# Value products of the second attention from four products of two batches each

## Chip, cores and metric

The kernel runs on one core of a Trainium2 chip. The metric is the device time of one execution in microseconds (us), from runs on the chip.

## What is computed

A cross attention with causal and key masks, then a transformer layer with rotary embedding and a mixture of eight experts (two per token), over 64 batches of 64 tokens with 128 features, in 16 heads of 8. The part that matters here is the second attention's values:

```python
v = (x @ Wv + bv).reshape(bsz, seq, H, HD).transpose(0, 2, 1, 3)
...
attn = jax.nn.softmax(scores, axis=-1)
ao = jnp.einsum('bhqk,bhkd->bhqd', attn, v)
```

Here x is the normalised input of the layer; the bias `bv` is folded into the output's bias.

## The kernel before

The work runs in three stages: the first attention (phase x, up to about 215 us of the profile), the second attention (phase f, up to about 450 us), and the experts. Both attentions run the same frame, over eight groups (`GROUPS`) of eight batches (`NB`), each group 512 tokens, or four tiles of 128 tokens (`TILES`).

For each batch, TensorE (`pe_phase`) issues in this order: the values of three batches back (`pe_values`, L370: eight products of the transposed probabilities with the value tensor, with 18 columns each), the scores of the next batch (`pe_scores`, L344), and the transposes of the probabilities of the last batch (`pe_transpose`, L355). ScalarE (`act_phase`) makes the exponentials (`act_exp`, L446) and copies the transposed probabilities out of PSUM (`act_pt`, L451). VectorE (`dve_phase`) takes the row maxima (L487), subtracts them (L493) and, every second batch, divides by the row sums (`dve_heads`). Once a group, TensorE turns the heads (`pe_outT`, L381) and projects them (`pe_project`, L391).

The order on each engine is written out by hand. Between these steps each engine runs a step of the preparation for a group ahead: `prepare_ahead` takes the steps 0 to 7 in turn, one per batch, so that step 3 comes with batch 0, step 5 with batch 2 and step 1 with batch 6. The preparation of phase f is in `f_pe_prepare`, `f_act_prepare`, `f_dve_prepare` and, on GpSimd, `pool_f_prepare`. Its first two rounds (groups 0 and 1 of phase f) run at the end of phase x. Its steps are:

- step 0 and 1: VectorE normalises the rows (`normed`, L529); TensorE turns them into `bank_a` (L705); ScalarE copies them to `normedT2` (L753). The copy writes each batch's 64 columns twice, side by side, so the tensor is [128, 8 batches, 2, 64].
- steps 2 to 4: the products for keys and queries, two of 512 columns each, into `bank_a` and `bank_b` (L725, L726), taken up by VectorE (L795), GpSimd (L935) and ScalarE (L762).
- step 5: the values. For each of the eight batches one product (L732) with the doubled 128 columns of `normedT2` as the stationary operand: each batch's 64 tokens come out on both halves of the 128 partitions. Four batches go to `bank_a`, four to `bank_b`, with one signal (`pf.v_ps`) for each bank. ScalarE copies them (L769) into the value tensor `v`, where the lower half of the partitions serves one half of the heads (u = 0) and the upper half the other (u = 1): for each bank two copies, one per u, each from partitions 64u to 64u+63 to the same partitions, and one signal (`pf.v`) for each bank. In ScalarE's queue the copies stand between the split of the queries (`q_hi`, L762) and the two halves of the queries by parity (L542), and after them comes the exponential of the next batch.

Before the turn of the heads, the projection and the turn for the gate (`gate_turn`, L835) TensorE waits in `f_banks_free` until the value copies have emptied the banks. From the third group on, ScalarE also scales the residual (`f_act_renorm`, L827) ahead of step 5, and TensorE turns rows for the gate (L835) and multiplies them (L842). `split_hi` (L872) on ScalarE and `split_lo` (L878) on VectorE split the experts' weights W1, one expert per group.

Of the kernel before, what the change touches and what calls it, by code (L numbers as in the profile page):

```python
# [25 lines left out]
B, S, D = 64, 64, 128  # L26
# [196 lines left out]
def build(nc, a, out, phases=3):  # L223
    ctx = ExitStack()
    with ctx:
# [133 lines left out]
        def pe_values(pe, p, n, b, par, g):  # L359

            if b == 0:
                pe.wait_ge(p.v, p.v_steps * (g + 1))
            pe.wait_ge(p.pt_sb, n + 1)
            if b % 2 == 0:
                hold(pe, p.heads, n // 2 - 1 if isinstance(n, int) else g * TILES + (b // 2) - 1)
            bb = b % 2
            o = av_bank[(b // 2) % 2][S * bb:S * (bb + 1), 0:H * VW].rearrange("p (t u j w) -> p t j u w", t=STACKS, u=2, j=2)
            for T in range(STACKS):
                for j in range(2):
                    ins = nc.tensor.matmul(o[:, T, j, :, :], pt_sb[b % 2][:, T * P + j * S:T * P + (j + 1) * S],  # L370
                                           v[par][:, b * STACKS + T, j, :, :], start=True, stop=True)
            ins.then_inc(p.av, 1)

        def pe_outT(pe, p, g, par):
# [270 lines left out]

        px.act_gate_copy = px.pe_gate_turn = px.pe_gate = px.act_gate = px.dve_gate = lambda eng, g, b: None
        px.dve_top_left = lambda dve: None

        pf = phase("f")
        pf.k_stack = k_stack["f"]  # L650
        pf.prepared = True
        pf.pe_prepare_after = pf.act_prepare_after = pf.dve_prepare_after = None
        pf.q_reads, pf.v_steps = 6, 2
        pf.k_ps = sem("f_k_ps")
        pf.k_rot = sem("f_k_rot")
        pf.k_sum = sem("f_k_sum")
# [18 lines left out]
        gain1 = sba("gain1", [P, D])  # L675
        shift1 = sba("shift1", [P, D])
        bias_f = sba("bias_f", [P, D])
        normedT2 = sba("normedT2", [P, NB, 2, S])
        turned = {k: [sba(f"turned_{k}{i}", [P, NB, S]) for i in range(2)] for k in ("q", "k")}
        summed = sba("summed", [P, TILES, D])  # L680
        renormed = sba("renormed", [P, TILES, D])
# [11 lines left out]


        def f_banks_free(pe, g):
            hold(pe, pf.v, 2 * min(g + 3, GROUPS) if isinstance(g, int) else (g + 3) * 2)
        pf.pe_setup = lambda pe: None
        pf.pe_bank_a_free = pf.pe_bank_b_free = f_banks_free
        pf.normed_free = pf.bias_added

        def f_pe_prepare(pe, g, par, step):
            if step in (1, None):
                pe.wait_ge(pf.normed, g + 1)
                for i in range(TILES):
                    ins = nc.tensor.transpose(bank_a[:, i * P:(i + 1) * P], normed[:, i, :], ident[:, :])  # L705
                ins.then_inc(pf.normedT_ps, 1)
            if first(g) and step == 2:

                pe.wait_ge(px.residual, GROUPS - 1)
                pe.wait_ge(f_weights, 16 * len(f_loads))  # L710
                pe.wait_ge(setup["f_out"], 1)
                nc.tensor.matmul(bank_b[:, 0:D], bv_wide[:, :], w_qkv["o"][:, :], start=True, stop=False)
                nc.tensor.matmul(bank_b[:, 0:D], ones_row[:, :], bo_f[:, :], start=False, stop=True).then_inc(setup["f_ps"], 1)
                pe.wait_ge(setup["f_out"], 1)
            for at, plain, turn, done, before in ((2, "k", "kr", pf.k_ps, None), (3, "q", "qr", pf.q_ps, pf.k_rot)):
                if step in (at, None):
                    if before is None:
                        pe.wait_ge(pf.normedT, g + 1)
                        hold(pe, pf.residual, g - 1)
                        if first(g):  # L720
                            pe.wait_ge(setup["f_out"], 2)
                    else:
                        pe.wait_ge(before, g + 1)
                    x = normedT2[:, :, 0, :]
                    nc.tensor.matmul(bank_a[:, :], w_qkv[plain][:, :], x, start=True, stop=True)  # L725
                    nc.tensor.matmul(bank_b[:, :], w_qkv[turn][:, :], x, start=True, stop=True).then_inc(done, 1)  # L726
            if step in (5, None):
                pe.wait_ge(pf.q_rot, g + 1)
                for half, bk in enumerate((bank_a, bank_b)):
                    for i in range(NB // 2):  # L730
                        bb = half * NB // 2 + i
                        ins = nc.tensor.matmul(bk[:, i * D:(i + 1) * D], normedT2[:, bb, :, :].rearrange("p u t -> p (u t)"),  # L732
                                               w_qkv["v"][:, :], start=True, stop=True)
                    ins.then_inc(pf.v_ps, 1)

        def value_views(t, half, u):
            n = NB * STACKS // 2
            return t[S * u:S * (u + 1), half * n:(half + 1) * n, :, u, 0:HD]

        def value_ps(half, u):  # L740
            return ((bank_a, bank_b)[half][S * u:S * (u + 1), :]
                    .rearrange("p (n u j w) -> p n u j w", u=2, j=2, w=HD)[:, :, u, :, :])

        def f_act_prepare(act, g, par, step):
            if first(g) and step == 4:
                for i in range(2):
                    act.wait_ge(px.k_in[i], 16 * K_READS * GROUPS // 2)
                    act.wait_ge(px.q_in[i], 16 * px.q_reads * GROUPS // 2)
                act.wait_ge(px.av, NB * (GROUPS - 1))
            if step == 1:  # L750
                act.wait_ge(pf.normedT_ps, g + 1)
                hold(act, pf.v_ps, g * 2)
                nc.scalar.activation(normedT2[:, :, :, :], bank_a[:, :].rearrange("p (b t) -> p b t", t=S)  # L753
                                     .unsqueeze(2).broadcast_to([P, NB, 2, S]), ACT.Copy).then_inc(pf.normedT, 1)
            for at, k, total, dst, done in ((4, "k", pf.k_sum, k_hi, pf.k_hi), (5, "q", pf.q_sum, q_hi, pf.q_hi)):
                if step == at:
                    act.wait_ge(total, g + 1)
                    if k == "k":
                        sent(act, pf.k_in, K_READS, g, par)
                    else:  # L760
                        hold(act, pf.qj, 2 * g)
                    nc.scalar.activation(dst[:, :], turned[k][0][:, :, :].rearrange("p b t -> p (b t)"),  # L762
                                         ACT.Copy).then_inc(done, 1)
            if step == 5:
                hold(act, pf.av, NB * (g - 1))
                for half in range(2):
                    act.wait_ge(pf.v_ps, 2 * g + half + 1)
                    for u in range(2):
                        ins = nc.scalar.activation(value_views(v[par], half, u), value_ps(half, u), ACT.Copy)  # L769
                    ins.then_inc(pf.v, 1)  # L770
                act_by_parity(act, pf, g, par)

        def f_dve_prepare(dve, g, par, step):
# [1153 lines left out]
```

## Time and profile before

| | |
|---|---|
| three timed runs | 717.31, 730.53, 730.73 us (median 730.53) |
| the profiled execution's own time | 721.68 us |
| its span, first to last instruction | 719.5 us |
| its mean granted clock of TensorE | 0.87 of full speed |
| busy: TensorE, VectorE, ScalarE, GpSimd | 79%, 67%, 50%, 43% |
| L370, values of the batches (TensorE) | 149.2 us |
| L732, value products (TensorE) | 15.7 us |
| L769, value copies (ScalarE) | 12.7 us |
| L753, copy of the turned rows (ScalarE) | 8.2 us |

The profile describes one execution. Times are in microseconds from the first instruction unless marked ns. PE is TensorE's matmul stream, DVE is VectorE, ACT ScalarE, POOL GpSimd. A product in 32-bit floats appears as two matmul records. A granted clock of 1.00 is 2.4 GHz and 0.50 is 1.2 GHz. Matmuls are pipelined, so that rows can overlap a little.

### The profile page before, as it was taken

How to read it: one execution, taken by the hardware profiler on the slowest of the kernel's cores; microseconds unless marked ns; L12 is line 12 of the kernel's file. 1: busy time of each engine (PE TensorE's matmuls, PEld its weight loads, DVE VectorE, ACT ScalarE, POOL GpSimd, SP SyncE). 2: the span in 40 equal slices, each digit the busy share in tenths (PEclk: the TensorE clock that was granted, in tenths of full speed). 3: DMA queues.
4: the chain of work that ended last, by engine and by line, in shares of the span. 5: the costliest groups of instructions: out<-in, count | busy, mean ns of one | idle time of the engine just before them, and what ended most of it. 6: DMA issues, size and time to landing. Idle time of an engine off the chain costs nothing. (4 is left out here: it accounts for less than half of the span.)

```text
span 719.5 us, 19340 instructions
## 1 busy us (share of the span) xinstructions
PE 567.9 (79%) x5814; PEld 459.6 (64%) x5815; DVE 482.9 (67%) x1422; ACT 361.3 (50%) x836; POOL 309.1 (43%) x338
## 2 busy tenths in 40 slices
PE   3769999999997999999999995017878888889500
PEld 1737778777685777778778884006667777777400
DVE  6568889888775688999998632843443444455387
ACT  2036766666472566577567532005554555555224
POOL 7240222221212125334532213377776777655574
PEclk9569999999997799999999555558998999999855
DMA  7577665554030542452345010022222222211154
GB/s 147 87 176 126 109 112 91 91 89 69 2 68 9 96 74 48 74 96 58 62 75 97 13 56 0 19 72 72 76 72 76 74 78 73 70 52 47 54 163 141
DMA packets 63025, 55.07 MB, mean 77 GB/s; under 512 B 12936, under 2 KB 51405, under 8 KB 62951
## 3 DMA queue, kind: packets, MB, share of 16 engines
q1 hardware_dynamic: 54088, 42.98, 31.6%
q0 software_dynamic: 4640, 9.07, 3.6%
q10 hardware_dynamic: 4224, 2.10, 1.0%
q8 instruction: 40, 0.66, 0.4%
q14 instruction: 33, 0.27, 0.2%
HBM read 23.82 MB, written 11.67 MB: 49 GB/s over the span
## 5 line engine op out<-in xcount | busy, mean ns | idle before, releaser
L370 PEld LDWEIGHTS bank<-v,pt_sb 128*64 128x64 f32 x2048 | 136.5, 145 | 34.1 <-issue 26.9
L370 PE MATMUL bank<-v,pt_sb 128*64 128x18 f32 x2048 | 149.2, 217 | 0.1
L446 ACT ACTIVATE probs<-shifted 128x512 f32<-128x512 f32 x128 | 80.2, 626 | 83.2 <-DVE shifted L493 82.6
L451 ACT ACTIVATE pt_sb<-bank 128x512 f32<-128x512 f32 x128 | 75.3, 588 | 44.5 <-PE bank L355 44.2
L487 DVE TENSOR_REDUCE row_max<-bank 128x8 f32<-128x512 f32 x128 | 87.0, 680 | 8.7 <-PE bank L344 8.6
L493 DVE TENSOR_TENSOR shifted<-bank,row_max 128x512 f32<-128x512 f32 x128 | 88.5, 692 | 4.8
L355 PE MATMUL bank<-ident,probs 128*128 128x128 f32 x512 | 86.3, 294 | 5.9 <-ACT probs L446 5.9
L1808 POOL DMA_INDIRECT y_rows<-y_out,dest x72 | 71.3, 990 | 43.8 <-DVE y_out L1725 27.9
L1566 PE MATMUL bank<-xe_hi,w_hi 128*128 128x128 f16 x288 | 67.0, 233 | 27.3 <-DVE xe_lo L1604 18.8
L1576 PE MATMUL bank<-w,hidden 128*128 x576 | 85.3, 293 | 0.9 <-DVE y_biased L1604 0.9
L1517 ACT ACTIVATE hidden<-bank,b 128x128 f32<-128x128 f32 x288 | 82.2, 368 | 2.5 <-PE bank L1566 1.0
L1508 ACT ACTIVATE xe_hi<-bank 128x128 f16<-128x128 f32 x72 | 19.9, 277 | 116.2 <-PE bank L1558 116.2
L1576 PEld LDWEIGHTS bank<-w,hidden 128*128 128x128 f32 x576 | 72.2, 197 | 6.4 <-issue 1.2
L1787 POOL DMA_INDIRECT sent_rows<-rows_out,slots_out x64 | 63.7, 995 | 27.7 <-issue 12.8
L1566 PE MATMUL bank<-xe_lo,w_hi 128*128 128x128 f16 x288 | 64.8, 225 | 0.0
L1566 PE MATMUL bank<-xe_hi,w_lo 128*128 128x128 f16 x288 | 64.6, 225 | 0.0
L355 PEld LDWEIGHTS bank<-ident,probs 128*128 128x128 f32 x512 | 57.5, 148 | 7.7 <-ACT probs L446 7.6
L1566 PEld LDWEIGHTS bank<-xe_hi,w_hi 128*128 x288 | 28.2, 98 | 49.8 <-issue 34.0
L1604 DVE TENSOR_TENSOR xe_lo<-bank,xe_hi 128x128 f16<-128x128 f32 x72 | 20.9, 290 | 43.1 <-ACT xe_hi L1508 40.2
L561 POOL TENSOR_TENSOR var_eps<-mean_var,power_row 128x4 f32<-128x4 f32 x16 | 3.2, 202 | 102.5 <-DVE mean_var L523 102.5
L1716 DVE COPY weight<-xr 128x1 f32<-128x1 f32 x72 | 10.9, 151 | 47.7 <-DMA y_rows<-y_out,dest 47.2
L1151 POOL COPY v<-w 64x512 f32<-64x512 f32 x16 | 10.4, 650 | 70.7 <-PE bank L370 68.5
(218 smaller groups left out, 1060.7 us busy)
## 6 DMA issues: line engine op xcount, KB each, us to landing
q_stack<-qj_hi SPq DMA_DIRECT2D x64, 128.0 KB, 4.6
xr<-sent_rows SPq DMA_DIRECT2D x72, 65.0 KB
w<-in_ctx SPq DMA_DIRECT2D x16, 256.0 KB, 4.2
q_stack<-qj_lo SPq DMA_DIRECT2D x32, 128.0 KB, 4.6
w<-in_W SPq DMA_DIRECT2D x16, 256.0 KB, 6.0
y_in<-y_rows SPq DMA_DIRECT2D x8, 512.0 KB, 3.7
xa<-in_x SPq DMA_DIRECT2D x8, 256.0 KB, 4.0
b<-in_ctxT SPq DMA_DIRECT2D x8, 256.0 KB, 5.0
```

The source lines that it names most:

```text
L355: ins = nc.tensor.transpose(pt_bank[b % 2][:, T * P:(T + 1) * P], probs[b % 2][:, 2 * T:2 * T + 2, :], ident[:, :])
L370: ins = nc.tensor.matmul(o[:, T, j, :, :], pt_sb[b % 2][:, T * P + j * S:T * P + (j + 1) * S], v[par][:, b * STACKS + T, j, :, :], start=T ...
L446: nc.scalar.activation(probs[b % 2][:, :, :], shifted[b % 2][:, :, :], ACT.Exp).then_inc(p.exp, 1)
L451: nc.scalar.activation(pt_sb[b % 2][:, :], pt_bank[b % 2][:, :], ACT.Copy).then_inc(p.pt_sb, 1)
L487: nc.vector.tensor_reduce(row_max[:, b % 2, :], score_bank[b % 2][:, :].rearrange("p (k t) -> p k t", t=S), axis=AX.X, op=ALU.max).then_in ...
L493: nc.vector.tensor_tensor(shifted[b % 2][:, :, :], score_bank[b % 2][:, :].rearrange("p (k t) -> p k t", t=S), row_max[:, b % 2, :].unsque ...
L1517: ins = nc.scalar.activation(hidden[q % 2][:, c * P:(c + 1) * P], h_bank[q % 2][:, c * P:(c + 1) * P], ACT.Gelu, bias=b1[:, :].rearrange(" ...
L1566: ins = nc.tensor.matmul(h_bank[q % 2][:, c * P:(c + 1) * P], w[:, :].rearrange("p (e f) -> p e f", e=E)[:, bass.ds(e, 1), c * P:(c + 1) * ...
L1576: ins = nc.tensor.matmul(y_bank[q % 2][:, 0:D], hidden[q % 2][:, c * P:(c + 1) * P], w2[:, :].rearrange("p (e f) -> p e f", e=E)[:, bass.d ...
L1604: return nc.vector.tensor_tensor(o, x, y, op)
L1787: pool.indirect_dma_start(sent_rows, bass.IndirectOffsetOnAxis(ap=slots_out[par][:, k:k + 1], axis=0), rows_out[par][:, k // TOP, k % TOP, ...
L1808: pool.indirect_dma_start(y_rows, bass.IndirectOffsetOnAxis(ap=dest[q % XBUF][:, :], axis=0), y_out[q % XBUF][:, :], None, bounds_check=NO ...
```

## The change

`normedT2` holds each column once, [128, 512], and ScalarE's copy writes 512 columns instead of 1,024. The value products are four instead of eight: each takes a tile of 128 tokens, which is two batches, as its stationary operand and writes into `bank_a` alone; the even batch comes out on partitions 0 to 63 and the odd batch on 64 to 127. There is one signal for all four. ScalarE makes four copies as before, now for each parity of the batch (`odd`) and each half of the heads (u): from partitions 64 odd and up to partitions 64 u and up. Where odd and u differ, the copy goes to the other half of the partitions. The value tensor holds the even batches first and then the odd ones, and `value_slot` gives a batch's place to `pe_values`. The one signal `pf.v` comes after the last copy, and the counts in the waits are adapted.

```diff
-                                           v[par][:, b * STACKS + T, j, :, :], start=True, stop=True)
+                                           v[par][:, p.value_slot(b) * STACKS + T, j, :, :], start=True, stop=True)
...
-        pf.q_reads, pf.v_steps = 6, 2
+        pf.q_reads, pf.v_steps = 6, 1
...
-        normedT2 = sba("normedT2", [P, NB, 2, S])
+        normedT2 = sba("normedT2", [P, TOK])
...
-            hold(pe, pf.v, 2 * min(g + 3, GROUPS) if isinstance(g, int) else (g + 3) * 2)
+            hold(pe, pf.v, min(g + 3, GROUPS) if isinstance(g, int) else g + 3)
...
+        pf.value_slot = lambda b: (b % 2) * TILES + b // 2
...
             if step in (5, None):
                 pe.wait_ge(pf.q_rot, g + 1)
-                for half, bk in enumerate((bank_a, bank_b)):
-                    for i in range(NB // 2):
-                        bb = half * NB // 2 + i
-                        ins = nc.tensor.matmul(bk[:, i * D:(i + 1) * D], normedT2[:, bb, :, :].rearrange("p u t -> p (u t)"),
-                                               w_qkv["v"][:, :], start=True, stop=True)
-                    ins.then_inc(pf.v_ps, 1)
-
-        def value_views(t, half, u):
-            n = NB * STACKS // 2
-            return t[S * u:S * (u + 1), half * n:(half + 1) * n, :, u, 0:HD]
-
-        def value_ps(half, u):
-            return ((bank_a, bank_b)[half][S * u:S * (u + 1), :]
+                for i in range(TILES):
+                    ins = nc.tensor.matmul(bank_a[:, i * D:(i + 1) * D], normedT2[:, i * P:(i + 1) * P],
+                                           w_qkv["v"][:, :], start=True, stop=True)
+                ins.then_inc(pf.v_ps, 1)
+
+        def value_views(t, odd, u):
+            n = TILES * STACKS
+            return t[S * u:S * (u + 1), odd * n:(odd + 1) * n, :, u, 0:HD]
+
+        def value_ps(odd, u):
+            return (bank_a[S * odd:S * (odd + 1), :]
                     .rearrange("p (n u j w) -> p n u j w", u=2, j=2, w=HD)[:, :, u, :, :])
...
-                hold(act, pf.v_ps, g * 2)
-                nc.scalar.activation(normedT2[:, :, :, :], bank_a[:, :].rearrange("p (b t) -> p b t", t=S)
-                                     .unsqueeze(2).broadcast_to([P, NB, 2, S]), ACT.Copy).then_inc(pf.normedT, 1)
+                hold(act, pf.v_ps, g)
+                nc.scalar.activation(normedT2[:, :], bank_a[:, :], ACT.Copy).then_inc(pf.normedT, 1)
...
                 hold(act, pf.av, NB * (g - 1))
-                for half in range(2):
-                    act.wait_ge(pf.v_ps, 2 * g + half + 1)
+                act.wait_ge(pf.v_ps, g + 1)
+                for odd in range(2):
                     for u in range(2):
-                        ins = nc.scalar.activation(value_views(v[par], half, u), value_ps(half, u), ACT.Copy)
-                    ins.then_inc(pf.v, 1)
+                        ins = nc.scalar.activation(value_views(v[par], odd, u), value_ps(odd, u), ACT.Copy)
+                ins.then_inc(pf.v, 1)
```

## Rows read from the trace of the kernel before

**Rows 1.** The page: TensorE's row of busy time, and its granted clock in slices.
```profile
PE 567.9 (79%) x5814; PEld 459.6 (64%) x5815; DVE 482.9 (67%) x1422; ACT 361.3 (50%) x836; POOL 309.1 (43%) x338
...
PEclk9569999999997799999999555558998999999855
```

**Rows 2.** Busy time by stretches: first and last of four successive groups, columns named first.
```profile
core 0: us, PE busy (x) PEld busy (x) DVE busy (x) ACT busy (x) POOL busy (x), PEclk, DMA share, GB/s
269.48:294.38 24.90, 23.64 (x276) 19.50 (x277) 21.99 (x55) 16.82 (x32) 10.83 (x12) 1.00 0.43 72
...
344.20:369.11 24.91, 23.65 (x277) 19.51 (x277) 22.91 (x67) 16.83 (x32) 10.85 (x12) 1.00 0.41 70
```

**Rows 3.** TensorE's waits, 269 to 395 us: total us, times, longest.
```profile
PE bank L705 <- DVE normed L529: 5.0, 5, 1.3
PE bank L355 <- ACT probs L446: 1.7, 5, 0.4
```

**Rows 4.** Timeline of TensorE, one group: start, duration, what, [idle before].
```profile
378.29 0.63 PE L355 MATMUL bank<-ident,probs 128*128 128x128 f32 x4
...
380.60 1.95 PE L732 MATMUL bank<-w_v,normedT 128*128 128x128 f32 x16
...
385.61 0.63 PE L835 MATMUL bank<-ident,zs 128*128 128x128 f32 x4
386.59 0.66 PE L355 MATMUL bank<-ident,probs 128*128 128x128 f32 x4 [0.35 <-ACT probs L446]
```

**Rows 5.** Timeline of ScalarE in the same group.
```profile
378.96 0.60 ACT L451 ACTIVATE pt_sb<-bank 128x512 f32<-128x512 f32 x1 [1.45 <-PE bank L355]
...
382.51 0.62 ACT L762 ACTIVATE q_hi<-turned_q 128x512 f16<-128x512 f32 x1
383.03 1.63 ACT L769 ACTIVATE v<-bank 64x256 f32<-64x256 f32 x4
384.68 1.34 ACT L542 ACTIVATE qj_hi<-q_hi,parity 128x512 f16<-128x512 f16 x2
385.93 0.61 ACT L446 ACTIVATE probs<-shifted 128x512 f32<-128x512 f32 x1
```

**Rows 6.** Timeline of VectorE in the same group.
```profile
387.71 0.69 DVE L878 SCALAR_TENSOR_TENSOR w_lo<-w,w_hi 128x512 f16<-128x512 f32 x1 [0.33 <-ACT w_hi L872]
```

**Rows 7.** Groups of instructions: count, busy us, mean ns, idle before.
```profile
L732 PE MATMUL bank<-w_v,normedT 128*128 128x128 f32 x128 | 15.7, 276 | 0.1
...
L456 ACT ACTIVATE heads_outT<-bank 128x512 f32<-128x512 f32 x16 | 9.5, 591 | 6.0 <-PE bank L381 6.0
...
L753 ACT ACTIVATE normedT<-bank 128x1024 f32<-128x1024 f32 x8 | 8.2, 1024 | 8.3 <-PE bank L705 8.3
```

**Rows 8.** Timeline after the first round of value products, ScalarE and TensorE.
```profile
202.54 0.61 ACT L446 ACTIVATE probs<-shifted 128x512 f32<-128x512 f32 x1
...
203.71 0.63 PE L355 MATMUL bank<-ident,probs 128*128 128x128 f32 x4
```

**Rows 9.** Timeline of TensorE: its waits elsewhere, and the projection before one.
```profile
236.96 0.66 PE L355 MATMUL bank<-ident,probs 128*128 128x128 f32 x4 [1.13 <-ACT probs L446]
...
266.99 1.15 PE L391 MATMUL bank<-w_o,heads_outT 128*128 128x128 f32 x8
269.48 0.66 PE L705 MATMUL bank<-ident,normed 128*128 128x128 f32 x4 [1.34 <-DVE normed L529]
...
394.99 0.39 PE L344 MATMUL bank<-k_stack_f,q_stack 128*128 128x64 f16 x8 [0.86 <-issue]
```

**Rows 10.** Busy time by stretches, for the clock: columns as in rows 2.
```profile
226.00:239.00 13.00, 10.70 (x125) 8.70 (x126) 11.47 (x24) 8.78 (x17) 3.69 (x3) 1.00 0.25 59
240.00:249.00 9.00, 8.75 (x61) 7.10 (x61) 4.87 (x11) 4.35 (x7) 2.04 (x2) 0.50 0.72 106
250.00:395.00 145.00, 137.29 (x1626) 114.00 (x1626) 130.28 (x353) 96.30 (x183) 57.39 (x63) 1.00 0.41 71
...
397.00:423.00 26.00, 26.00 (x208) 24.02 (x208) 12.59 (x36) 12.22 (x23) 2.93 (x4) 0.50 0.16 48
```

More of the change, by code:

```diff
@@ L647, in build @@
         px.dve_top_left = lambda dve: None
+        px.value_slot = lambda b: b
         pf = phase("f")
@@ L723, in f_pe_prepare @@
                         pe.wait_ge(before, g + 1)
-                    x = normedT2[:, :, 0, :]
-                    nc.tensor.matmul(bank_a[:, :], w_qkv[plain][:, :], x, start=True, stop=True)
-                    nc.tensor.matmul(bank_b[:, :], w_qkv[turn][:, :], x, start=True, stop=True).then_inc(done, 1)
+                    nc.tensor.matmul(bank_a[:, :], w_qkv[plain][:, :], normedT2[:, :], start=True, stop=True)
+                    nc.tensor.matmul(bank_b[:, :], w_qkv[turn][:, :], normedT2[:, :], start=True, stop=True).then_inc(done, 1)
             if step in (5, None):
                 pe.wait_ge(pf.q_rot, g + 1)
-                for half, bk in enumerate((bank_a, bank_b)):
-                    for i in range(NB // 2):
-                        bb = half * NB // 2 + i
-                        ins = nc.tensor.matmul(bk[:, i * D:(i + 1) * D], normedT2[:, bb, :, :].rearrange("p u t -> p (u t)"),
-                                               w_qkv["v"][:, :], start=True, stop=True)
-                    ins.then_inc(pf.v_ps, 1)
-        def value_views(t, half, u):
-            n = NB * STACKS // 2
-            return t[S * u:S * (u + 1), half * n:(half + 1) * n, :, u, 0:HD]
-        def value_ps(half, u):
-            return ((bank_a, bank_b)[half][S * u:S * (u + 1), :]
+                for i in range(TILES):
[7 more added lines that the diff above has]
+            return (bank_a[S * odd:S * (odd + 1), :]
                     .rearrange("p (n u j w) -> p n u j w", u=2, j=2, w=HD)[:, :, u, :, :])
```

## Prediction

> **What bounds the kernel now.** I read the page first: span 719.5 us, TensorE busy 79%, and a row for TensorE's granted clock that isn't flat [rows 1]. The change touches only the second attention's preparation, eight rounds of it, one for each group of eight batches; its value products start between 198 and 381 us. So I took the busy time by stretches, one stretch for each of four successive groups: each lasts 24.9 us, TensorE is busy for 23.6 of them and VectorE for 22 to 22.9 [rows 2]. That looks like a stage bound by TensorE, from which any matmul taken away would come back in full. The list of waits corrects this: in the five groups from 269 to 395 us TensorE has two waits per group, 0.35 us for ScalarE's exponentials and about 1.0 for VectorE's normalised rows [rows 3]. So in each group there is a point at which TensorE arrives early and another engine sets the time. What counts is on which side of that point the removed work lies.
>
> The timeline of one such group (the others repeat it) shows it. On TensorE the value products (L732) start at 380.60, after the transposes at 378.29; the next point where it waits is the transpose at 386.59, for the exponential [rows 4]. ScalarE, from the same transposes at 378.29, takes up its copy at 378.96 and from there has no idle time at all: copies, the split of the keys, four activations of the residual, an exponential, the split of the queries (382.51), the four value copies (383.03, 1.63 us), the two halves of the queries (384.68), the exponential at 385.93, whose end at 386.54 releases TensorE [rows 5]. So between 378.96 and 386.54 the chain is ScalarE's; the value products lie beside it, and TensorE already has 0.35 us to spare.
>
> **The change part by part.** *Value products.* Eight products of 128x128 (16 records) become four (8 records). The 128 records are busy 15.7 us in all, 1.95 us a group [rows 4, 7]; half of it goes, 0.98 us a group, 7.8 us in all. In the five groups from 281 us it gives nothing: all of it lies between the two points above, and TensorE's wait grows from 0.35 to 1.33 us. Behind the waiting transpose stand the values and scores of the next batches, as before. Downstream nothing comes earlier either: VectorE's next step waits for ScalarE's split of W1, which follows the same exponential on ScalarE [rows 6]; the normalised rows for which TensorE then waits come from VectorE's queue behind it. The round at 230.56 and its wait of 1.13 us at 236.96 have the same form [rows 9], so nothing there. The round at 257 us is nearly so (a few tenths at most, and then TensorE waits 1.34 us for VectorE at 269.48 [rows 9]): nothing. In the first round, at 198 us, TensorE does not wait: its transpose at 203.71 has its exponential ready at 202.54+0.61=203.15 [rows 8], so it may come 0.5 us earlier. Sum: 0.5 us of 7.8.
>
> *The copy of the turned rows.* ScalarE wrote each column twice (1,024 per partition, 1024 ns); now 512, as L456 does in 591 ns: 0.43 us less, eight times, 3.5 us [rows 7]. It stands just after TensorE's transposes at the group's start, before ScalarE's chain; ScalarE waits for work there before and after it (its idle time before L753 is 8.3 us in eight [rows 7]). Nothing, with 0.43 a group as its upper bound.
>
> *The value copies.* As many (four) of as many elements (64 partitions by 256), but two of the four now read one half of the partitions and write the other. Nothing in the trace shows such a copy. Lower bound: no change, 1.63 us for four [rows 5]. Upper bound: the crossing ones take the time of a copy of 512 per partition, 0.6 instead of 0.4 us, so 0.4 us a group on ScalarE's chain, 2.8 us over seven groups. I take no change, since the shape is the same. They now wait for all four products together; these would end 0.98 us earlier, at about 381.6, and the copies only start at 383.03, so that wait costs nothing. With it gone from cover it would cost up to 1 us a group.
>
> *Order and counts.* The slot of a batch in the value tensor changes, and one signal stands for two; no instruction and no DMA is added or moved past another queue. The second bank is not written by the values any more, but its next writer waits for the value copies' last signal as before. Nothing.
>
> **The clock.** This is where I expect the change to show. The granted clock is at 1.00 (2.4 GHz) from 226 to 239, then at 0.50 (1.2 GHz) for the next 10 us, then 1.00 up to 395 and 0.50 again from 397 to 423 [rows 10]. What stood ahead: before the first fall TensorE had waited 1.13 us, and the work on both sides was only the small products of the batches and their transposes; before the second it stood still for 0.86 us, again with batches alone behind it [rows 9]. The waits of 0.35 us never took it down, nor did the one of 1.34 us at 269.48, which has the projection (1.15 us of 128-column products) ahead of it and four transposes behind it [rows 9]. The change makes, in five groups, a wait of 1.33 us in the midst of batches, with half of the value products ahead of it gone: much like the two that were followed by a fall. The price of a fall: in the 9 us from 240 to 249 TensorE is busy for 8.75 at half clock [rows 10], which is 4.4 us of work done in 8.8, so 4.4 us lost; as bounds 3.5 (the later wait of 0.9 for VectorE covers part) and 5. How many of the five will fall lies between none and all; since two of two such waits fell here but neither row has the four transposes of the gate beside it, I take three: 13.2 us.
>
> The Trainium skill, "TensorE: Matmul & The Clock Gate", section "Why this matters for your kernels", ties a drop in the middle of a kernel to idle gaps of several microseconds; by that rule no fall would be added and the sum would be 721.2. Here the trace does not agree: two falls follow waits of 1.13 and 0.86 us.
>
> **Sum.** Against the profiled execution, 721.68 us (span 719.5 and 2.2 around it): -0.5 + 13.2 = 734.4, say 734. The three timed runs before are 717.3, 730.5 and 730.7, so this execution lies between them; their spread of 13 us is itself about three such falls.
>
> **Rivals.**
> *The clock stays as it is*: the cut is hidden beside ScalarE and no wait of 1.33 us takes the clock down, 721.68-0.5 = 721.2. For it: the 1.34 us wait without a fall, and the gate's transposes beside the new wait. Against: the two falls. The rule cited above from the Trainium skill ("TensorE: Matmul & The Clock Gate") would have it come out this way.
> *The cuts reach the end*: faster. ScalarE's chain would have to give way, by its copies starting earlier, or each group's later wait would have to shrink. At most 7.8+3.5 = 11.3, 710.4; with the products alone 713.9. Against: no idle time on ScalarE from 378.96 to 386.54. It decides where ScalarE has idle time in that stretch.
> *Dearer copies across the halves*: ScalarE's chain grows by 0.4 us a group, 2.8 us: 724.0; if each crossing copy took 0.4+0.4, 5.6 us, 726.8.
> *Falls in all five groups*, each at 5 us: 721.2+25 = 746: slower.
>
> **How the numbers follow.** Forecast, one to four falls more (726 to 741): 0.48. Clock as before: 0.25. The cuts reach the end: 0.12. Dearer copies: 0.05. All five: 0.10. The range takes these but the outermost: 718 to 746; cases of both signs against 721.7 are in it, and the forecast's own range is 726 to 741. About 2% is what a measurement of this kernel can tell from no change; against the median of 730.53 this is 715.9 and 745.1. Faster 0.12, slower 0.20 (all five, and falls with more in the other stages in the timed runs), the same 0.68.
>
> **What would show it.** Half of the records at L732, and L753 at about 590 ns. TensorE's wait at L355 for the exponential at about 1.3 us instead of 0.35 where the clock stayed up; ScalarE without idle time between its copy and that exponential; four value copies in 1.6 us. Groups of 24.9 us where the clock stays, of 28 to 30 where it falls, and the granted clock at 0.50 shortly after some of these waits until the next key and query products. It would be wrong if groups became 24 us or shorter, or if the clock row stayed as it was.

## The result, and the profile after

| | before | after |
|---|---|---|
| median of the timed runs | 725.06 us (4 runs, 717.31 to 730.73) | 745.02 us (4 runs, 735.36 to 748.86) |
| time of the profiled execution | 721.68 us | 748.86 us |
| its span | 719.5 us | 746.7 us |

The ratio after to before is 1.030, 95% interval 1.020 to 1.040: the change makes the kernel slower. Ratios and their intervals here come from the faster runs of both kernels, so they are not the quotients of the medians, which take in every run. When the changed kernel was timed once more (`after_again`, below), the ratio was 1.019 (1.007 to 1.031). The profiled execution is the longest of its four, so nothing below rests on it alone: there are four traces of the changed kernel and three of the kernel before.

The page of the changed kernel, TensorE's row and its granted clock, which answer to [rows 1]:

```profile
PE 593.5 (79%) x5750; PEld 480.5 (64%) x5751; DVE 483.5 (65%) x1422; ACT 358.7 (48%) x836; POOL 309.1 (41%) x338
...
PEclk9985999999998698689979555556999999999855
```

TensorE has 64 records fewer and is busy 25.6 us longer (593.5 against 567.9). That can't be work that was added; it is mostly the same work at a lower clock, as the stretches below show.

What the edited lines cost, groups of instructions of the changed kernel (count, busy us, mean ns, idle before):

```profile
L731 PE MATMUL bank<-w_v,normedT 128*128 128x128 f32 x64 | 8.6, 277 | 0.1
...
L752 ACT ACTIVATE normedT<-bank 128x512 f32<-128x512 f32 x8 | 4.8, 597 | 10.1 <-PE bank L707 10.1
...
L767 ACT ACTIVATE v<-bank 64x256 f32<-64x256 f32 x32 | 12.7, 396 | 0.3
```

Against [rows 7]: 7.1 us fewer at the value products, 3.4 us fewer at the copy, and the value copies cost what they did. So every part does what it says, and in the five groups nothing of it reaches the end. One group of the changed kernel on TensorE (columns as in [rows 4]); the value products start at 375.43:

```profile
375.43 1.06 PE L731 MATMUL bank<-w_v,normedT 128*128 128x128 f32 x8
376.42 1.11 PE L370 MATMUL bank<-v,pt_sb 128*64 128x18 f32 x16
...
379.95 0.63 PE L833 MATMUL bank<-ident,zs 128*128 128x128 f32 x4 [0.24 <-POOL zs L956]
...
381.40 0.66 PE L355 MATMUL bank<-ident,probs 128*128 128x128 f32 x4 [0.83 <-ACT probs L446]
...
383.31 1.09 PE L355 MATMUL bank<-ident,probs 128*128 128x128 f32 x4
```

and on ScalarE in the same group:

```profile
373.78 0.60 ACT L451 ACTIVATE pt_sb<-bank 128x512 f32<-128x512 f32 x1 [1.45 <-PE bank L355]
...
377.33 0.62 ACT L760 ACTIVATE q_hi<-turned_q 128x512 f16<-128x512 f32 x1
377.85 1.62 ACT L767 ACTIVATE v<-bank 64x256 f32<-64x256 f32 x4
379.50 1.33 ACT L542 ACTIVATE qj_hi<-q_hi,parity 128x512 f16<-128x512 f16 x2
380.74 0.61 ACT L446 ACTIVATE probs<-shifted 128x512 f32<-128x512 f32 x1
```

ScalarE has no idle time between its copy and the exponential, and the distance from its first start to the exponential's is 6.96 us, in [rows 5] 6.97. From the value products to the waiting transpose TensorE is busy 4.90 us instead of 5.64, and the 0.74 us have become waiting: 0.24 us for GpSimd's rows, which is new, and 0.83 instead of 0.35 for the exponential:

```profile
375.43:381.40 5.97, 4.90 (x66) 4.22 (x64) 5.52 (x19) 5.88 (x14) 3.80 (x3) 1.00 0.30 67
```
```profile
380.60:386.59 5.99, 5.64 (x74) 5.06 (x73) 5.54 (x19) 5.89 (x14) 3.30 (x3) 1.00 0.23 68
```

(Busy time by stretches, the kernel after and then the one before.) Then, 1.9 us after that wait, the same four transposes take 1.09 instead of 0.66 us: the clock has fallen. Four successive groups show what that costs (columns as in [rows 2]):

```profile
292.14:321.80 29.66, 28.59 (x271) 24.39 (x269) 22.38 (x56) 16.74 (x33) 10.96 (x13) 0.77 0.35 59
321.80:350.55 28.75, 27.45 (x271) 23.30 (x269) 23.21 (x68) 16.72 (x33) 10.72 (x13) 0.82 0.36 61
350.55:375.43 24.88, 22.91 (x271) 18.68 (x269) 22.90 (x68) 16.41 (x33) 10.94 (x13) 1.00 0.42 70
375.43:403.71 28.28, 27.21 (x271) 23.15 (x269) 23.29 (x68) 16.52 (x33) 10.84 (x13) 0.82 0.36 62
```

The third group keeps its clock and lasts 24.88 us, as before the change, with TensorE busy 0.74 us less. The other three hold a stretch at half clock and last 3.4 to 4.8 us longer. After the fifth such wait, at 409.69, the clock falls as well, and from 426 it stays down:

```profile
409.69 0.66 PE L355 MATMUL bank<-ident,probs 128*128 128x128 f32 x4 [1.22 <-ACT probs L446]
```
```profile
412.00:420.00 8.00, 8.00 (x58) 7.93 (x59) 2.82 (x7) 3.28 (x6) 0.00 (x0) 0.50 0.87 129
426.00:451.00 25.00, 25.00 (x198) 23.18 (x197) 11.65 (x34) 10.97 (x21) 2.54 (x2) 0.50 0.16 49
```

The last fence is busy time by stretches. Both rows have TensorE busy without a pause at 0.50: here the engine itself is the bound, and there is nothing beside it that hides the clock.

**Where the 27.2 us of the two spans lie.** 9.6 us lie ahead of the first value products (207.83 against 198.26), in the first attention, which the change doesn't touch; 17.5 from there to the experts; 0.2 behind. The stretch ahead ran at half clock in the changed kernel and at full clock before:

```profile
54.00:76.00 22.00, 22.00 (x153) 16.43 (x152) 11.34 (x28) 8.22 (x14) 1.22 (x2) 0.50 0.55 95
```
```profile
52.00:76.00 24.00, 22.91 (x297) 18.07 (x295) 20.48 (x47) 15.99 (x28) 3.79 (x5) 1.00 0.82 137
```

(The first is of the kernel after, the second of the one before.) Whether that belongs to the change is one of the questions of the experiments.

### The profile page after: what moved, and what is told of

Its sections match the earlier page's. It is cut to its first block and busy times, and to the rows that moved or that the text cites. A ratio compares the mean times of both kernels' runs of the same rounds, so it can differ in the third digit from the quotient of the medians.

```text
span 746.7 us, 19208 instructions
## 1 busy us (share of the span) xinstructions
PE 593.5 (79%) x5750; PEld 480.5 (64%) x5751; DVE 483.5 (65%) x1422; ACT 358.7 (48%) x836; POOL 309.1 (41%) x338
## 5 line engine op out<-in xcount | busy, mean ns | idle before, releaser
L370 PEld LDWEIGHTS bank<-v,pt_sb 128*64 128x64 f32 x2048 | 146.6, 154 | 37.0 <-issue 28.0
L370 PE MATMUL bank<-v,pt_sb 128*64 128x18 f32 x2048 | 159.4, 224 | 0.1
L355 PE MATMUL bank<-ident,probs 128*128 128x128 f32 x512 | 93.8, 313 | 9.8 <-ACT probs L446 9.8
L1564 PE MATMUL bank<-xe_hi,w_hi 128*128 128x128 f16 x288 | 66.5, 232 | 27.7 <-DVE xe_lo L1602 17.5
L355 PEld LDWEIGHTS bank<-ident,probs 128*128 128x128 f32 x512 | 62.6, 158 | 11.8 <-ACT probs L446 11.7
```

Of the source, the lines that this page charges most:

```text
L355: ins = nc.tensor.transpose(pt_bank[b % 2][:, T * P:(T + 1) * P], probs[b % 2][:, 2 * T:2 * T + 2, :], ident[:, :])
L1564: ins = nc.tensor.matmul(h_bank[q % 2][:, c * P:(c + 1) * P], w[:, :].rearrange("p (e f) -> p e f", e=E)[:, bass.ds(e, 1), c * P:(c + 1) * ...
```

## The experiments

Theory 1 is the prediction's: the removed products turn into a wait of TensorE at L355, and that wait brings the falls of the clock. Rivals: the missing products as such, wherever the wait is (theory 2); the copies across the halves of the partitions or the new order of the values (theory 3). Below, "the gated wait" is the one at L355 for ScalarE's exponential, one in each of the five groups from 281 us on; "the last stretch" runs from the last value products to the start of the experts, and holds the last group. Rows of waits have the columns of [rows 3].

### The missing products, the copies

`refill` is the changed kernel with four unread value products more, into the bank that has become free:

```diff
                 ins.then_inc(pf.v_ps, 1)
+                for i in range(TILES):
+                    nc.tensor.matmul(bank_b[:, i * D:(i + 1) * D], normedT2[:, i * P:(i + 1) * P],
+                                     w_qkv["v"][:, :], start=True, stop=True)
```

> The changed kernel with four more value products of 128x128 issued right behind its four, into the second bank, whose results nobody reads: TensorE has the load of the kernel before again, everything else (short copy of the turned rows, crossing value copies, one signal) stays as in the changed kernel. Theory (the cut only turns work into waiting beside ScalarE's chain, and the clock then falls more often): back to the time of the kernel before, 715 to 731 us, ratio about 1.00, with no more falls in the second attention than before. Rival (the crossing copies, the order of the copies or the single signal cost the time): stays near 745 us, ratio about 1.03.

Measured: median 723.1 us of 6 runs beside 719.8 of the kernel before, ratio 1.010 (1.002 to 1.019). In its trace (706.4 us) the four groups last 24.9 us, no gated wait is followed by a fall, and the last stretch is 59.53 us instead of 74.89:

```profile
379.88:439.41 59.53, 45.92 (x510) 40.89 (x508) 36.34 (x142) 30.12 (x61) 16.26 (x23) 0.80 0.24 50
```
```profile
403.71:478.60 74.89, 61.38 (x502) 55.31 (x500) 36.90 (x141) 31.19 (x61) 16.24 (x23) 0.59 0.19 40
```

(First `refill`, then the changed kernel: the last stretch in busy time by stretches.) Giving the work back, without using it, takes most of the loss away; the short copy, the new order of the values and the single signal are still in it, so they aren't its main cause. The interval leaves them up to 1.9%, though none of the stages compared here shows it.

`half_products` is the kernel before without the second bank's four products, the copies and the order as they were:

```diff
-                    for i in range(NB // 2):
+                    for i in range(NB // 2 if half == 0 else 0):
...
-                    ins.then_inc(pf.v_ps, 1)
+                ins.then_inc(pf.v_ps, 2)
```

> The kernel before, where the four value products of the second bank are left out (that bank's values are stale, so the output is not the reference's) and both signals come with the first four; long copy and straight value copies as before. Theory: TensorE's cut alone makes the loss, so about 740 us, ratio 1.02 to 1.03, with waits of about 1.0 to 1.3 us at L355 and falls of the clock behind them. Rival (copies or signals): about 721, ratio 1.00 or below.

Measured: 749.96 us of 6 runs (731.72 to 753.42), beside 719.8. Gated waits of 0.83 and, in the last group, 1.22 us; falls behind three of five; a last stretch of 75.80 us. The loss comes with the products' removal alone. Its stale values could send tokens to other experts, so I use its stages up to there.

`crossing` is the kernel before with value copies that read the other half of the partitions:

```diff
-            return ((bank_a, bank_b)[half][S * u:S * (u + 1), :]
+            return ((bank_a, bank_b)[half][S * half:S * (half + 1), :]
```

> The kernel before, except that the value copies read the same partitions as in the changed kernel: all four copies of a bank's two halves from partitions 64*half on, so two of four go across the halves (the product is the same on both halves, so the values are unchanged). Theory: copies still 0.40 us each, ratio 1.00. Rival (crossing is dearer): copies of 0.5 us or more, ScalarE's chain longer, ratio above 1.00 and up to 1.015.

Measured: 719.72 us of 12 runs, ratio 1.005 (0.998 to 1.012); one of the twelve lasted 1698 us, and why is not known. The source row of its value copies (min, median, max ns) has the crossing and the straight ones together:

```profile
L769 ACT ACTIVATE v<-bank x32: 367/398/413, 201.5 to 390.4; 64x256 f32<-64x256 f32 x32
```

Half of the 32 cross, and the longest took 413 ns. Theory 3 falls.

### The wait or the work

`gap_fill` is the changed kernel with four unread products just ahead of the transpose that waits, so that the value products stay halved but TensorE works instead of waiting; `gap_fill2` has two there:

```diff
+                    if p.name == "f" and b == 4:
+                        hold(pe, pf.residual, g)
+                        fill(pe, bank_b, 4)
```

> The changed kernel with four idle products of 128x128 (two weight matrices, results unread) per group of the second attention, put ahead of the transposes that wait for the exponential in batch 4 (where TensorE stands still about 0.8 to 1.1 us per group). Theory: they take the place of the wait and keep the clock up, so groups of 24.9 us, no fall at that place in the five groups with a gate or in the first one, and a time at or below the kernel before's: 715 to 725 us, ratio 0.98 to 1.00. If the waiting itself (and not the clock) cost the time: stays near 745 us or above.

> The changed kernel with two unread products of 128x128 (half of gap_fill's four, 0.5 us) ahead of the transposes that wait in batch 4. Theory: the remaining wait is about 0.4 us, as in the kernel before, groups of 24.9 us and at most one fall at that place: 713 to 727 us, ratio 0.99 to 1.01. If the number of products matters and not the wait: falls at two or more of the five waits, ratio 1.01 to 1.02.

Measured: `gap_fill` 717.97 us of 12 runs, ratio 1.003 (0.999 to 1.008); `gap_fill2` 722.6 of 10 runs. TensorE's waits in both traces, 265 to 412 us, first with four, then with two:

```profile
PE bank L355 <- ACT probs L449: 0.3, 1, 0.3
```
```profile
PE bank L355 <- ACT probs L449: 2.3, 5, 0.8
```

In neither is there a fall in the four groups before the last; a group of `gap_fill` is

```profile
290.80:315.69 24.89, 23.74 (x278) 19.62 (x277) 21.99 (x56) 16.40 (x33) 10.95 (x13) 1.00 0.42 71
```

where the changed kernel had 29.66. So the products need not be value products, nor stand where these stood. In the last group the gated waits are 0.33 and 0.78 us, with no fall just behind either; but the clock fell some 9 us later, behind another wait of 0.85 us, and the last stretches took 67.3 and 66.8 us.

`long_chain` and `longer_chain` go the other way: the kernel before with all its products, and ScalarE's chain made longer by two and by four extra value copies into a spare tensor (the lines are those of `longer_chain`; in `long_chain` the extra copy comes for the second bank only):

```diff
                         ins = nc.scalar.activation(value_views(v[par], half, u), value_ps(half, u), ACT.Copy)
+                        ins = nc.scalar.activation(value_views(spare, half, u), value_ps(half, u), ACT.Copy)
```

> The kernel before, all of its products kept, with two more copies on ScalarE behind the value copies of the second bank, into a tensor that nobody reads (0.8 us more on ScalarE's chain in each round). Theory (ScalarE's chain sets the group and TensorE's wait brings the clock down): the wait at L355 in the gated groups grows from 0.35 to about 1.15 us, groups of 25.7 us where the clock stays, and falls behind some of the waits as in the changed kernel; in all ratio 1.015 to 1.035. If only the missing products, not the wait, bring the clock down: groups of 25.7 us and no further fall, ratio about 1.007. If ScalarE's chain does not bound: ratio 1.00 and groups of 24.9 us.

> The kernel before, all of its products kept, with four more copies on ScalarE behind the value copies (twice as many as in long_chain, 1.6 us a round), whose results nobody reads. Theory 1 (a wait of TensorE that is long enough takes the clock down by itself, and 0.90 us in long_chain was just too short): waits of 1.4 to 1.6 us at L355, groups of 26.1 us where the clock stays, falls behind most of the waits, ratio 1.02 to 1.04. Theory 2 (it takes the missing products too): groups of 26.1 us and hardly a fall, ratio about 1.01.

Measured: `long_chain` 718.01 us of 4 runs, ratio 0.998 (0.992 to 1.005), and `longer_chain` 763.51, ratio 1.050 (1.043 to 1.057). TensorE's waits at L355 from 265 to 400 us in `long_chain`, and then one of its groups:

```profile
PE bank L355 <- ACT probs L446: 4.5, 5, 0.9
```
```profile
310.30:335.76 25.46, 23.65 (x278) 19.51 (x277) 22.91 (x68) 17.38 (x35) 10.74 (x13) 1.00 0.41 69
```

The same of `longer_chain`, the waits from 265 to 426 us (the sixth is that of an earlier round, 0.71 us):

```profile
PE bank L355 <- ACT probs L446: 6.8, 6, 1.2
```
```profile
356.11:386.87 30.76, 29.50 (x279) 25.27 (x277) 23.31 (x68) 18.27 (x37) 10.94 (x13) 0.78 0.33 56
```

`long_chain` missed what theory 1 expected: waits of 0.90 us, five of them, and no fall behind any. `longer_chain` has waits of 1.22 us and a fall behind all five, with every product in place. So a long enough wait does it alone; a wait near 0.85 us does it only sometimes, and the one trace with all products beside it had none. The groups also show what a longer chain costs by itself: 0.56 us a group for 0.8 us of copies (25.46 and not 24.9). One group of `long_chain` took 27.27 us: the clock fell at 299.4, for 3.4 us, 10 us behind the gated wait and just behind that for VectorE's normalised rows.

`short_chain` is the changed kernel without the two crossing copies:

```diff
-                    for u in range(2):
+                    for u in (odd,):
```

> The changed kernel without the two value copies that cross the halves (half of the values stay stale, so the output is not the reference's): 0.8 us less on ScalarE's chain. Theory: the wait at L355 shrinks from 0.83 to nearly nothing, gated groups of about 24.1 us, few or no falls at that place, 710 to 722 us, ratio 0.985 to 1.00: the cut on TensorE pays once ScalarE's chain is as short. If ScalarE's chain is not what holds TensorE: groups stay at 24.9 us and the falls stay, 740 us.

Measured: 727.03 us of 4 runs. Its groups last 24.3 us, 0.6 less than in any other kernel here, with one wait of 0.4 us at L355 in all and without falls:

```profile
363.05:387.35 24.30, 22.91 (x271) 18.69 (x270) 22.81 (x68) 15.62 (x31) 10.86 (x13) 1.00 0.42 72
```

That is the rival "the cuts reach the end" made true by force: once ScalarE's chain is 0.8 us shorter, the groups follow by 0.6. The total missed the expectation all the same: its last stretch took 71.93 us, since the clock fell at 402.4, behind a wait of 1.73 us late in the last group. Its stale values allow other choices of experts, too.

### The falls counted, and what is chance

`after_again` is the changed kernel with nothing edited, timed once more; `after_look1`, `after_look2`, `before_look1` and `before_look2` are single executions of the two kernels, also unedited.

> The changed kernel once more, for a second trace of it and for its time beside the two kernels below on the same chip. Theory: 735 to 750 us, ratio about 1.03; falls of the clock behind three to five of the waits at L355 in the groups with a gate, each making the group 3.4 to 4.8 us longer, and groups of 24.9 us where none follows.

> The kernel before, unchanged, one more look. If the slow start of the first attention is a chance of the execution, about half of the looks at either kernel have their first value products at about 208 us and the others at about 198; if it belongs to the change, those of the kernel before are at 198. No fall of the clock behind the five waits of 0.35 us by the theory that the added wait brings the falls. Its last stretch, from the last value products to the experts: 59.5 us if that is the rule and 70.95 was the exception, else about 71.

> The changed kernel, unchanged, one more look. First value products at 208 us if the slow start belongs to the change, at 198 in half of the looks if it is chance. By the theory that the waits of 0.83 us bring falls: two to four falls in the five groups, each worth 3.4 to 4.8 us, and a last stretch of about 75 us; by the rival that the traces so far were unlucky, fewer and about 60 us.

> As for the first of these looks at the kernel before: first value products at 198 us if the slow start belongs to the change, at 208 in half of the looks if it is chance; no fall in the five groups; a last stretch of 59.5 us or about 71.

> As for the first of these looks at the changed kernel: first value products at 208 us if the slow start belongs to the change, at 198 in half of the looks if it is chance; two to four falls in the five groups; a last stretch of about 75 us.

Measured, us; "rounds 0 to 3" are the value products' starts of the first to the fourth round, "four groups" from the fourth to the eighth:

| trace | first value products | rounds 0 to 3 | four groups | falls in them | last stretch |
|---|---|---|---|---|---|
| before | 198.26 | 82.71 | 99.63 | 0 | 70.95 |
| before_look1 | 198.16 | 82.71 | 99.60 | 0 | 70.89 |
| before_look2 | 198.50 | 81.83 | 101.29 | 0 (one at 296) | 58.24 |
| after | 207.83 | 84.31 | 111.57 | 3 | 74.89 |
| after_again | 208.07 | 85.40 | 106.82 | 2 | 75.79 |
| after_look1 | 198.48 | 81.27 | 103.35 | 1 | 75.84 |
| after_look2 | 198.48 | 85.34 | 103.31 | 1 | 75.83 |

The means differ by 4.9 us ahead of the first value products, 1.7 in the first rounds, 6.1 in the four groups and 8.9 in the last stretch. "Falls" are those behind a gated wait; the one at 296 stands behind the wait for VectorE's normalised rows.

Ahead of the first value products two of the four traces of the changed kernel are early: the late start is a chance of the execution, and its 9.6 us are not a part of what the change costs in the stage that it touches. Whether it comes more often with the change stays open: of the 17 traces with an unedited first attention (all but `keep_all`'s), 7 are late, 6 among the 9 with the changed preparation and 1 among the 8 with the old one. `gap_fill` gives a bound: it has the changed preparation and a late start in its trace, and its ratio is 1.003 with 1.008 as the upper end, so that more frequent late starts can be worth 6 us at most, unless something in it makes up for more.

The falls behind the gated waits. `short_chain` and the kernels with other unread products around the wait are left out, and so are `gap_fill`, which has the wait in the last group only, and `gap_fill2`'s one of 0.78 us there:

| wait ahead | products | falls |
|---|---|---|
| gated wait of 0.33 to 0.39 us (before three times, `refill`, `crossing`, `gap_fill2`) | all, or replaced | 0 of 29 |
| 0.83 us, and 0.24 ahead of it (changed kernel four times, `half_products`) | half | 9 of 20 |
| 0.90 us (`long_chain`) | all | 0 of 5 |
| 1.22 us, last group (changed kernel four times, `half_products`) | half | 5 of 5 |
| 1.22 us (`longer_chain`) | all | 5 of 5 |

The nine falls of the second row made their groups 3.3 to 4.8 us longer than 24.9, in the mean 3.8. The length alone doesn't decide: the waits of 0.91 us for VectorE's normalised rows, at L705, are longer than those of 0.83, and of the twelve in the three traces of the kernel before one was followed by a fall (the one at 296).

### With the clock held up

If the loss is the clock's, unread products at the waits behind which it fell should give it back, and more. `keep_warm` is the changed kernel with `gap_fill`'s four, three behind each projection and some through the last group; `keep_all` has more in the first attention and after the last batch; `before_warm` is `keep_warm`'s set in the kernel before, with only one product at the gated wait:

```diff
+                    if p.name == "f" and g == GROUPS - 2 and b == NB - 1:
+                        fill(pe, bank_a, 4)
+                    if p.name == "f" and last(g) and b != 4:
...
+                        fill(pe, bank_b if b < 4 else bank_a, 0 if b in (5, 6) else 2)
...
+                            if p.name == "f":
+                                fill(pe, bank_a, 3)
```

> The changed kernel with unread products of 128x128 in TensorE's waits of the second attention: four at batch 4 of each group, three after each projection, four where the last group's first scores wait for their transfers, two per batch in the last group (batches 0 to 3 and 7). Theory: beside the falls of the changed kernel, those of the first group (about 10 us at half clock) and of the last group (27 us at half clock) go or shorten, which gives back up to 4 and 13 us: 700 to 718 us, ratio 0.975 to 0.995. If keeping TensorE occupied costs as much as the clock gives: ratio 1.00.

> The kernel of keep_warm with such products at the start of the first attention too (four each ahead of the transposes of its batches 0 and 1, where TensorE waits about 1.5 us and the clock sometimes comes up only at 74 to 77 us instead of 48 to 51) and six at the end of each attention. Theory: the spread of some 12 us between executions comes mostly from that start, so the slow executions go: median 695 to 712 us, ratio 0.965 to 0.985, and a smaller spread than 710 to 731. Otherwise as keep_warm.

> The kernel before, all eight value products kept, with the unread products of keep_warm at the same places of the second attention (three after each projection, four ahead of the last group's first scores, two per batch in the last group), but only one instead of four at batch 4, since TensorE waits only 0.35 us there. Theory: the value products lie beside ScalarE's chain, so with the clock held the change is worth nothing: as keep_warm, about 716 us, ratio 0.985 to 1.00, with gated groups of 24.9 us. If the cut does pay once the clock is held, this kernel is 3 us or more behind keep_warm, near 720 us and above.

Measured:

| kernel | median, us | beside it, before | ratio (interval) |
|---|---|---|---|
| keep_warm | 716.39 (6 runs) | 719.83 | 0.991 (0.984 to 0.998) |
| keep_all | 715.35 (6 runs) | 719.83 | 0.994 (0.988 to 1.000) |
| before_warm | 713.47 (12 runs) | 719.47 | 0.994 (0.988 to 0.999) |

The stretch that fell in the changed kernel stays up in all three; of `keep_all`, by busy time:

```profile
249.00:427.00 178.00, 171.80 (x2027) 146.38 (x2026) 151.78 (x433) 111.46 (x216) 66.94 (x77) 1.00 0.37 66
```

The last stretch is 60.53, 60.09 and 60.27 us. `keep_all` missed its 695 to 712 us: it took the half clock out of the first attention too, but the median didn't follow. `before_warm` is level with `keep_warm`, or under it: once the clock is held, the halved value products are worth nothing that these runs can tell. All three lie 0.6 to 0.9% under the kernel before, with intervals that just reach or nearly reach 1; by their medians they are the fastest versions of this study.

## Why the prediction was right or wrong

*The cut lies beside ScalarE's chain and gives nothing in the five groups.* Right: 24.88 us where the clock stayed, and 24.3 only when ScalarE's chain itself was cut (`short_chain`). The wait was forecast at 1.33 us; in the last group it is 1.22, in the four before it 0.83, with 0.24 ahead of it for GpSimd's rows at L833, which the prediction hadn't seen.

*The first round gives 0.5 us.* Right, though in the profiled execution the round became 1.4 us shorter: the second value products follow after 30.86 us (207.83 to 238.69) instead of 32.30. The rest is the clock's: its mean over the round was 0.89 and before 0.84. Where both had 0.89, the round took 31.44 us before (`before_look2`) and 30.92 after (`after_look1`), which is 0.5:

```profile
198.50:229.94 31.44, 27.12 (x283) 21.27 (x281) 19.10 (x44) 14.82 (x27) 4.91 (x5) 0.89 0.25 43
```
```profile
198.48:229.40 30.92, 26.46 (x275) 20.61 (x273) 19.03 (x44) 14.19 (x27) 4.92 (x5) 0.89 0.25 44
```

*The short copy, the crossing copies, order and counts: nothing.* Right: 597 and 396 ns, a total of 4.8 and 12.7 us on ScalarE, and `crossing` at 1.005 (0.998 to 1.012). The rival of dearer copies is out.

*The rounds at 230 and 257 us: nothing.* Missed, by 1.6 and 1.5 us in the profiled execution (28.38 and 25.07 instead of 26.82 and 23.59). TensorE's wait at the first became 2.00 us at 245.08, and both rounds hold more of the half clock: the mean granted clock of the two is 0.76 and 0.93, before 0.81 and 1.00. Three of the four traces of the changed kernel have it so; in `after_look1` the rounds take 26.77 and 23.58 us. That it comes from the missing products isn't shown: `crossing`, with all of them and a wait of 1.12 us, has 29.61 and 25.09 us. The prediction had looked for falls only from 281 us on.

*The clock falls behind three of the five waits, at 4.4 us each: 13.2.* This is the step that failed: the term for the falls was mis-sized, in the number of the first four and in the price of the fifth. The mechanism was right, and the rival that the clock stays as it is fell. In the profiled execution even the sum looks near, 11.9 us from three falls in the four groups. But over four traces the first four waits brought 7 falls in 16, at 3.8 us each, and 6.1 us between the means; and the fifth was counted like the others and isn't like them. In the last group there is no preparation of a next group, so nothing lifts the clock again soon and no chain of another engine hides TensorE: a fall there takes the last stretch from 58 to 60 us (`before_look2`, `refill`, `crossing`, `long_chain`) to 74.9 to 75.8 us, and it came five times in five. Against an execution that doesn't fall in that group, the term of this one fall should have been 15 to 17 us, not 4.4. Its row was at hand: 26 us busy at 0.50 without a pause, from 397 to 423 [rows 10]. And its count of two falls behind two such waits had left out the four waits of 0.91 us at L705 in the same trace, none of which was followed by a fall.

*The base.* The sum was made against one execution which held a part of that loss already: its clock fell at 396, behind the wait of 0.86 us [rows 9], which made its last stretch 70.95 us. Of three traces of the kernel before, two have that and one has not (58.24). Between the means the last stretch is worth 8.9 us; against executions that didn't fall there it would be 15 to 17. Against the one execution that was the base, the fifth fall measured 3.9 to 4.9 us, so that there 4.4 was right, but by luck: that base had paid for most of such a fall already.

*The sum.* Forecast were 12.7 us on a span of 719.5. Between the mean spans (713.4 of three, 735.2 of four) lie 21.8: 16.7 in the stage (1.7 in the first rounds, forecast at -0.5; 15.0 from the fourth value products on, forecast at 13.2, with 8.9 of it in the last stretch) and 4.9 from the start, forecast at nothing. So the change was worth 1.7% in the forecast and is worth 1.9 to 3.0% by the two ratios, and the forecast of no change that can be measured, with 0.68, stood on the wrong side. A second slip made that number too large: the chances were measured from the median of three runs, 730.53, while later sets of 11 to 24 runs of the kernel before had medians of 719.5 to 724.5. From 720 a forecast of +12.7 is already close to the 2% bound.

*The rule.* The Trainium skill, "TensorE: Matmul & The Clock Gate", section "Why this matters for your kernels", ties a drop within a kernel to idle gaps of several microseconds between bursts of matmuls. This case's traces don't agree: there are falls behind waits of 0.83 to 1.22 us, 19 in 35, and none behind 29 of at most 0.39.

## What to carry to other kernels

Work that is cut beside another engine's chain turns into waiting, and on TensorE waiting can cost the clock, which is paid at another place and at another price than the cut. Before such a cut, shorten the chain beside it, or put unread products where the engine would wait. Price a fall by where the clock comes back: in a stage with slack it cost 3.8 us, in the last group, with TensorE as the bound and nothing to lift it, 15 to 17. And look at the clock row of several executions before taking one of them as the base: three traces of the same kernel spanned 704.1 to 719.5 us with not one instruction different.

## What the runs showed of the hardware

- A copy of 64 partitions by 256 from PSUM to the other half of the partitions costs ScalarE what a straight one does (median 398 ns of 32, half of them crossing; 400 in the kernel before).
- Falls of the granted clock follow waits under 1 us, but not each time: the same wait of 0.83 us, with the same instructions around it, was followed by a fall 9 times in 20. The wait of about 0.85 us late in the last group was so in two of the three traces of the kernel before, in `gap_fill` and in `gap_fill2`, but not in `refill`, `crossing` and `long_chain` (0.92 us there).
- The first attention ran at half clock from 53 to 76 us in some executions and not in others, with TensorE's timelines equal within 0.1 us from 23 to 46 us (within 0.02 for the two kernels of this comparison). It shifts all that follows by 9 to 10 us. What decides it, and whether the changed preparation makes it more frequent, is open.
- 1.6 us more of work on ScalarE's chain cost 39 us at the median (`longer_chain`, 763.51 beside 724.51), of which the chain's own length accounts for at most 13 (1.6 in each of eight rounds); its trace also has the late start, 9 to 10 us.
